# Gate and up columns of a feed-forward in five chunks of 440 instead of six of 352

### Which function is being tuned?

```python
def _L0_xattn_ref(x, cond, Wq, bq, Wkv, bkv, Wp, bp):
    ...
    q = _fq_sym(q, axis=-1); k = _fq_sym(k, axis=-1); v = _fq_sym(v, axis=2)
    attn = jnp.einsum('bhqd,bhkd->bhqk', q, k)
    attn = jax.nn.softmax(attn.astype(jnp.float32), axis=-1)
    attn = _fq_unsigned(attn, axis=-1)
    out = jnp.einsum('bhqk,bhkd->bhqd', attn, v)
    ...
    return out @ Wp + bp

def _moe_forward(...):
    ...
    for e in range(E):
        gu = x @ gate_up_proj[e].T
        gate, up = (gu[:, :I_MOE], gu[:, I_MOE:])
        cur = jax.nn.silu(gate) * up @ down_proj[e].T
        out = out + cur * combine[:, e:e + 1]
    out = out + jax.nn.sigmoid(x @ shared_gate_w.T) * shared   # shared: the same with 704 features

x = x + jnp.tanh(g_xattn[0]) * _L0_xattn_ref(_layernorm(x), ctx_2048, ...)
x = x + jnp.tanh(g_ffn[0]) * _L0_ffn_ref(_layernorm(x), ...)
```

### Which lines change?

The chunk is 440 columns, so five chunks hold the 2112 features, the last with 352. A chunk's borders no longer fall on an expert's, and `gate_chunk` makes one operation per expert that a chunk touches. The chunks take positions s = 8, 10, 12, 14 and 0 of the next tile (six chunks went on to s = 2 and 4 before). The third, fourth and fifth group of `turn_h` move from s = 5, 6, 8 to 2, 5, 6, with their copies, and `down`, in ten pieces at s = 4, 5, 6, 7, 8, 9 to 13, goes in six, at s = 3, 4, 5, 6, 7 and the last at s = 2 of the tile after. `acc_all` keeps two tiles instead of 16.

```diff
-CHUNK = 2 * I_MOE
-CHUNKS = FEATS // CHUNK
+CHUNK = 5 * I_MOE // 2
+CHUNKS = -(-FEATS // CHUNK)
...
-        acc_all = sb("acc_all", [P, TILES, HEADS], F32)
+        acc_all = sb("acc_all", [P, 2, HEADS], F32)
...
             if s >= 8:
                 return t - 1, (s - 8) // 2
-            if s < 4:
-                return t - 2, 4 + s // 2
+            if s < 2:
+                return t - 2, CHUNKS - 1
             return -1, 0
+
+        def span_of(c):
+
+            return CHUNK * c, min(CHUNK * (c + 1), FEATS)
...
             def gate_chunk(n, c):
 
                 pool.wait_ge(s_gr, CHUNKS * n + c + 1)
-                for e, a, b in ([(2 * c, 0, I_MOE), (2 * c + 1, I_MOE, CHUNK)] if 2 * c < EXPERTS
-                                else [(EXPERTS, 0, CHUNK)]):
-                    chain.inc(pool.tensor_scalar(th[:, a:b], th[:, a:b], 1.0, comb[:, e:e + 1], ALU.add, ALU.mult))
+                lo, hi = span_of(c)
+                for e in range(EXPERTS + 1):
+                    a = max(lo, I_MOE * e) - lo
+                    b = (min(hi, I_MOE * (e + 1)) if e < EXPERTS else hi) - lo
+                    if a < b:
+                        chain.inc(pool.tensor_scalar(th[:, a:b], th[:, a:b], 1.0, comb[:, e:e + 1], ALU.add,
+                                                     ALU.mult))
...
@@ ScalarE, attend @@
+                    if s == 2 and real(t - 2):
+                        copy_h(t - 2, 2)
                     if s == 5 and real(t - 2):
-                        copy_h(t - 2, 2)
+                        copy_h(t - 2, 3)
                     if s == 6 and real(t - 2):
-                        copy_h(t - 2, 3)
+                        copy_h(t - 2, 4)
...
-                    if s == 9 and real(t - 2):
-                        copy_h(t - 2, 4)
...
@@ TensorE, turn_att, turn_xn2, turn_h @@
-                wait(pe, s_hc, len(GROUPS) * (n - 1) + 2)
+                wait(pe, s_hc, len(GROUPS) * (n - 1) + 3)
...
-                wait(pe, s_hc, len(GROUPS) * (n - 1) + 4)
+                wait(pe, s_hc, len(GROUPS) * n)
...
-                if g == 2 and real(n + 1):
+                if g == 3 and real(n + 1):
                     pe.wait_ge(s_x1, n + 2)
-                if g == 4 and real(n + 1):
-                    pe.wait_ge(s_lc, n + 2)
...
@@ TensorE, attend @@
-                    if s == 3 and real(n):
-                        make_up(n, c)
                     if 0 <= U - LAG < UNITS:
                         times_v(U - LAG, 0)
...
+                    if s == 2 and back:
+                        turn_h(t - 2, 2)
+                    if s == 2 and real(t - 3):
+                        down(t - 3, 14, BLOCKS)
+                    if s == 3 and back:
+                        down(t - 2, 0, 2)
                     if s == 4 and back:
-                        down(t - 2, 0, 3)
+                        down(t - 2, 2, 4)
                     if s == 5 and back:
-                        turn_h(t - 2, 2)
+                        turn_h(t - 2, 3)
                     if s == 6 and back:
-                        turn_h(t - 2, 3)
+                        turn_h(t - 2, 4)
                     if s == 7 and back:
-                        down(t - 2, 8, 11)
+                        down(t - 2, 10, 14)
...
-                    if s % 2 == 1 and s != 3 and real(n):
+                    if s % 2 == 1 and real(n):
                         make_up(n, c)
...
                     if s == 5 and back:
-                        down(t - 2, 3, 6)
+                        down(t - 2, 4, 7)
...
                     if s == 6 and back:
-                        down(t - 2, 6, 8)
+                        down(t - 2, 7, 10)
...
-                    if s == 8 and back:
-                        turn_h(t - 2, 4)
-                        down(t - 2, 11, 12)
-                    if 9 <= s <= 13 and back:
-                        down(t - 2, s + 3, s + 4)
```

More of the change, by code:

```diff
@@ L522, in gate_chunk @@
                 pool.wait_ge(s_gr, CHUNKS * n + c + 1)
-                for e, a, b in ([(2 * c, 0, I_MOE), (2 * c + 1, I_MOE, CHUNK)] if 2 * c < EXPERTS
-                                else [(EXPERTS, 0, CHUNK)]):
-                    chain.inc(pool.tensor_scalar(th[:, a:b], th[:, a:b], 1.0, comb[:, e:e + 1], ALU.add, ALU.mult))
+                lo, hi = span_of(c)
[5 more added lines that the diff above has]
+                                                     ALU.mult))
                 pool.wait_ge(s_pool, chain.k)
                 wait(pool, s_h, CHUNKS * n + c)
-                pool.tensor_tensor(ga[:, :], th[:, :], gate[:, :], ALU.mult).then_inc(s_ga, 1)
+                pool.tensor_tensor(ga[:, 0:hi - lo], th[:, 0:hi - lo], gate[:, 0:hi - lo], ALU.mult).then_inc(s_ga, 1)
             def make_bias(U):
@@ L660, in exp_row @@
                 act.activation(E[U % 4][:, :], S[U % 2], ACT.Exp, bias=bias[:, U % 4:U % 4 + 1],
-                               scale=s_all[:, t, s:s + 1], accum_out=acc_all[:, t, s:s + 1]).then_inc(s_ex, 1)
+                               scale=s_all[:, t, s:s + 1], accum_out=acc_all[:, t % 2, s:s + 1]).then_inc(s_ex, 1)
             def copy_att(n):
@@ L679, in read_gate @@
                 act.wait_ge(s_gm, CHUNKS * n + c + 1)
-                act.activation(th[:, :], FG[:, 0:CHUNK], ACT.Tanh, scale=0.5)
-                act.activation(gate[:, :], FG[:, 0:CHUNK], ACT.Copy).then_inc(s_gr, 1)
+                lo, hi = span_of(c)
+                made = FG[:, 0:hi - lo]
+                act.activation(th[:, 0:hi - lo], made, ACT.Tanh, scale=0.5)
+                act.activation(gate[:, 0:hi - lo], made, ACT.Copy).then_inc(s_gr, 1)
             def copy_h(n, g):
@@ L837, in invert_sums @@
                 dve.wait_ge(s_ex, HEADS * (n + 1))
-                chain.inc(dve.reciprocal(rinv, acc_all[:, n, :]))
+                chain.inc(dve.reciprocal(rinv, acc_all[:, n % 2, :]))
             def normalise_att(n):
@@ L885, in h_chunk @@
                     wait(dve, s_ht, len(GROUPS) * n)
-                dve.tensor_tensor(h_rows[:, CHUNK * c:CHUNK * (c + 1)], ga[:, :], FU[:, 0:CHUNK],
-                                  ALU.mult).then_inc(s_h, 1)
+                lo, hi = span_of(c)
+                dve.tensor_tensor(h_rows[:, lo:hi], ga[:, 0:hi - lo], FU[:, 0:hi - lo], ALU.mult).then_inc(s_h, 1)
             def attend(t):
@@ L1085, in make_gate @@
                     pe.wait_ge(s_gw, 16 * N_GW)
+                lo, hi = span_of(c)
                 for m in range(CH):
-                    last = pe.matmul(FG[:, 0:CHUNK], xn2_t[:, bass.ts(m, P)],
-                                     gu_w[:, m, 0, CHUNK * c:CHUNK * (c + 1)], start=(m == 0), stop=(m == CH - 1))
+                    last = pe.matmul(FG[:, 0:hi - lo], xn2_t[:, bass.ts(m, P)], gu_w[:, m, 0, lo:hi],
+                                     start=(m == 0), stop=(m == CH - 1))
                 last.then_inc(s_gm, 1)
@@ L1093, in make_up @@
                 wait(pe, s_h, CHUNKS * n + c)
+                lo, hi = span_of(c)
                 for m in range(CH):
-                    last = pe.matmul(FU[:, 0:CHUNK], xn2_t[:, bass.ts(m, P)],
-                                     gu_w[:, m, 1, CHUNK * c:CHUNK * (c + 1)], start=(m == 0), stop=(m == CH - 1))
+                    last = pe.matmul(FU[:, 0:hi - lo], xn2_t[:, bass.ts(m, P)], gu_w[:, m, 1, lo:hi],
+                                     start=(m == 0), stop=(m == CH - 1))
                 last.then_inc(s_um, 1)
```

### What did one profiled run look like?

The page is one execution under the profiler, slowest core; times in us unless marked ns, Lnnn a source line. Parts: engine busy times, 40 slices in busy tenths (PEclk is TensorE's granted clock), DMA queues, the critical chain, the costliest instruction groups (busy, mean ns, idle before and its releaser), DMA issues.

```text
span 967.9 us, 21313 instructions
## 1 busy us (share of the span) xinstructions
PE 859.5 (89%) x7504; PEld 507.1 (52%) x7504; DVE 793.9 (82%) x1531; ACT 731.8 (76%) x964; POOL 414.5 (43%) x877
## 2 busy tenths in 40 slices
PE   6754777899999999999999999999999999999978
PEld 5642454445555555554555555555555555555555
DVE  5995999898989888888888898979898988888611
ACT  3564778787978787888788888878787879787822
POOL 4994553343344343424343434344334334343442
PEclk9986887699999999999999999999999999999999
DMA  5953897999999999999999999999999999999910
GB/s 188 256 122 77 162 183 129 169 176 182 176 176 179 176 169 189 171 173 180 176 172 176 173 191 174 170 173 180 176 177 172 184 184 168 186 172 174 176 30 12
DMA packets 589211, 160.44 MB, mean 166 GB/s; under 512 B 576304, under 2 KB 588080, under 8 KB 589104
## 3 DMA queue, kind: packets, MB, share of 16 engines
q1 hardware_dynamic: 584448, 151.86, 90.5%
q10 hardware_dynamic: 4656, 7.22, 2.4%
HBM read 14.30 MB, written 2.10 MB: 17 GB/s over the span
## 4 chain that ended last, share of the span: by engine, by line
PE 52%; DVE 17%; DMA 13%; issue 8%; POOL 7%; ACT 2%; SPq 1%; DVEq 0%; POOLq 0%; ACTq 0%
DVE kept L830 12%; PE OB L1124 11%; PE X L1024 10%; PE OB L1041 9%; PE FG L1087 8%; PE FU L1095 7%; DMA turns<-early 7%; DMA turns<-ints 5%; PE FT L1111 2%; POOL ints L444 1%; POOL ints L443 1%; POOL turns L442 1%; PE FT L1059 1%; POOL turns L430 1%; ACT h_both L688 1%
## 5 line engine op out<-in xcount | busy, mean ns | idle before, releaser
L830 DVE CUSTOM_DVE_ANT_0 kept<-X,zero,mx 128x1024 f32<-128x1024 f32 x256 | 328.2, 1282 | 44.7 <-DVE mx L830 27.3
L830 DVE CUSTOM_DVE_ANT_0 kept<-X,zero 128x1024 f32<-128x1024 f32 x256 | 312.2, 1219 | 18.7 <-PE X L1024 11.0
L660 ACT ACTIVATE ints<-kept,bias,s_all 128x2048 uint16<-128x2048 f32 x128 | 268.2, 2095 | 48.4 <-POOL bias L533 44.9
L660 ACT ACTIVATE early<-kept,bias,s_all 128x2048 uint16<-128x2048 f32 x128 | 267.8, 2092 | 29.0 <-POOL bias L533 22.3
L533 POOL TENSOR_SCALAR bias<-mx,nsq_all 128x1 f32<-128x1 f32 x256 | 67.8, 265 | 388.5 <-DVE mx L830 383.9
L1024 PE MATMUL X<-k_cols,q_swap 64*128 64x512 bf16 x512 | 203.9, 399 | 28.8 <-DVE mx L830 28.4
L1024 PE MATMUL X<-k_cols,q_cols 64*128 64x512 bf16 x512 | 203.7, 399 | 26.8 <-DVE mx L830 20.4
L1041 PEld LDWEIGHTS OB<-v_rows,turns 128*128 128x128 f16 x4096 | 137.8, 96 | 142.3 <-issue 110.2
L1041 PE MATMUL OB<-v_rows,turns 128*128 128x16 bf16 x4096 | 183.5, 171 | 15.6 <-DMA turns<-early 10.5
L1124 PE MATMUL OB<-d_w,h_both 128*128 128x256 f32 (+1 forms) x544 | 153.7, 400 | 0.0
L1095 PE MATMUL FU<-gu_w,xn_t 128*128 128x352 f32 x384 | 138.1, 482 | 3.5 <-DVE h_both L886 3.5
(11 more groups left out here) (131 smaller groups left out, 857.0 us busy)
## 6 DMA issues: line engine op xcount, KB each, us to landing
k_cols<-q_swap SPq DMA_DIRECT2D x32, 128.0 KB, 3.7
q_swap<-q_cols SPq DMA_DIRECT2D x32, 128.0 KB, 2.8
turns<-ints SPq DMA_TRANSPOSE x256, 3.3
turns<-early SPq DMA_TRANSPOSE x256, 3.4
gu_w<-in_w_gate ACTq DMA_DIRECT2D x4, 528.0 KB, 4.5
gu_w<-in_w_up ACTq DMA_DIRECT2D x4, 528.0 KB, 4.8
xr<-in_ctx SPq DMA_DIRECT2D x16, 128.0 KB, 4.3
h_both<-in_x ACTq DMA_DIRECT2D x4, 512.0 KB, 4.6
```

Source lines behind the costliest of these rows:

```text
L660: act.activation(E[U % 4][:, :], S[U % 2], ACT.Exp, bias=bias[:, U % 4:U % 4 + 1], scale=s_all[:, t, s:s + 1], accum_out=acc_all[:, t, s:s ...
L830: dve.tensor_tensor_reduce(out=S[U % 2][:, HALF * half:HALF * (half + 1)], in0=X[half][:, :], in1=zero[:, :].broadcast_to([P, HALF]), scal ...
```

### How long did it take before?

| what | before |
|---|---|
| median of 3 runs | 970.87 us |
| profiled execution, its own time | 969.7 us |
| span of its profile | 967.9 us |
| TensorE matmul busy | 859.5 us (89%), 7504 matmuls |
| VectorE busy | 793.9 us (82%) |
| ScalarE busy | 731.8 us (76%) |
| GpSimd busy | 414.5 us (43%) |
| gate and up matmuls, 352 columns | 768 of 478 to 482 ns, 274.6 us |
| VectorE copies of score halves | 512 of 1219 to 1282 ns, 640.4 us |
| ScalarE gate reads, L680 | 96 of 445 ns |
| GpSimd product L528 | 96 of 935 ns |
| DMA transposes, issue to landing | 512, median 3.3 to 3.4 us |

### Faster or slower?

New time over old: 1.032, so slower.

| | before | after |
|---|---|---|
| median | 969.29 us (966.75 to 977.07, 4 runs) | 1001.26 us (994.84 to 1005.74, 4 runs) |
| ratio, 95% interval | | 1.032 (1.0283 to 1.0358) |
| profiled execution, its own time; span | 969.7; 967.9 us | 994.84; 993.0 us |
| matmuls | 7504 | 7376 |
| one tile of 16 units, mean of 11 | 50.89 us | 52.46 us |

What follows compares the result with a forecast made beforehand. It took TensorE and VectorE in turns as the limit; fewer matmul groups would save 0.7 us a tile, 11 us over 16 tiles with the last tile's chain unchanged, so 970.9 less 11 gives 960 us, between 947 and 974.

Steps and rivals of the forecast that it cites:

- Six groups of matmuls fewer save 1.0 us a tile, of which about 0.7 counts: TensorE per tile: down from ten groups to six, gate and up twelve to ten; 0.3 to 1.1 us expected.
- TensorE and VectorE take turns at setting the pace: Steady stretch, 50.9 us a tile: scores waited 60.1 us for VectorE's copies, copies 12.7 us for scores; neither alone limits.
- GpSimd gains operations, but it has room: GpSimd, per chunk: more operations like the one of 0.415 us, with no cost counted for them.
- the way to a slower kernel: GpSimd's chunk work delays the next bias, positions 5 to 7 lose time; 0.8 us a tile, 984 us; slower chance 0.11.
- In positions 9 to 13 VectorE takes over as the limit, so not all counts: Positions 9 to 13, where most removed groups lie: VectorE becomes the limit, so not all of 1.0 us counts.
- The figures of 2.7 to 3.2 us for VectorE: Positions 9 to 13: VectorE's need per unit, set against about 3.05 us for TensorE.
- Positions 6 and 7 get heavier on TensorE; at worst positions 5 to 7 each lose half a microsecond: TensorE: 6 and 7 heavier, 4 lighter; in the slower case turns and down blocks crowd 5 to 7.

### Why was the prediction wrong?

Forecast was 960 us with 52% for a gain; measured was 1001.26 us, 3.2% slower.

**The main cause.** The wider chunk lengthened one link of a chain between in-order engines: GpSimd's weighting and product of a chunk grew from 1.8 to 2.3 us, VectorE stood still ahead of the first h product of a tile for 1.36 us instead of 0.87, and the score copies behind it came later in four of five chunks. Measured from the first score copy of one unit to that of the next, the four stretches of a tile that hold these h products grew by 1.87 us. With GpSimd's work per chunk cut back to its old length (part of the weighting left out) the kernel took 983.92 us, 17 us less than the changed kernel; VectorE's wait was back at 0.87 us and 1.46 of the 1.87 us were gone. With VectorE's h product placed half a unit later, and nothing left out, it took 984.52 us. In the kernel before, one more GpSimd operation of 1.09 us per chunk gave 1041.46 us.

**A second cause** of 0.67 us a tile: four down blocks stand ahead of the router's matmul on TensorE at position 7, where three stood before, and three at position 6 instead of two, and VectorE waits for the logits for 1.83 us instead of 1.13. With the four blocks of position 7 moved behind the router the kernel took 974.24 us; that takes away the older part of the wait as well, so its 27 us are more than the change had cost there, some 11 us. With h half a unit later and the four blocks behind the router, it took 965.98 us against 970.26 us for the kernel before measured beside it. Those 4 us are not the gain of five chunks: the kernel before still has its own wait at the router, of 1.13 us a tile.

Step by step:

- *Six groups of matmuls fewer save 1.0 us a tile, of which about 0.7 counts.* A down group of six took 1.48 us from start to start, before and after, so the cost per matmul and group that this rests on held in that one pair of groups. In the eleven stretches outside the router and the h products of chunks 0 to 3 the tile became 0.98 us shorter. That it comes so near to 1.0 is luck in part: 0.35 of it lies where VectorE's h product of the sixth chunk fell away, and 0.31 between unit 0 and 1. No run shows what the saved groups alone are worth. Whatever its source, the gain was outweighed.
- *TensorE and VectorE take turns at setting the pace.* Incomplete. The waits that were read, of scores for copies and of copies for scores, are those inside the score loop. VectorE's waits for the logits (1.13 us a tile) and ahead of the first h product (0.87 us) stood in the same trace, both on the path, and were not put in the sum.
- *GpSimd gains operations, but it has room.* This is the step that failed: the added GpSimd work was put at nothing in the sum. Busy 43% of the span says that it could do more work, not that it may finish later. Its work on a chunk cannot start before the bias of the same turn, and VectorE cannot pass the product; from the start of the bias to the start of the h product it was 2.28 us before and 2.79 after. The prediction did name longer GpSimd work as part of the way to a slower kernel, with a growth from 1.8 to 2.4 us that was near the measured one (1.84 to 2.34), and held it for unlikely. But it saw it hold back the bias of the next unit, and not the h product. The bias was indeed late, yet moving only VectorE's h product brought 17 us back with the bias still behind the product.
- *In positions 9 to 13 VectorE takes over as the limit, so not all counts.* TensorE works on these positions while VectorE goes through units 11 to 15. The stretches from unit 12 to 13 and from 14 to 15 took 2.61 us before and 2.61 and 2.62 after, so the saved groups indeed gave nothing back there. The figures of 2.7 to 3.2 us for VectorE left its waits out: 11 to 12 took 4.01 us before and 4.58 after.
- *Positions 6 and 7 get heavier on TensorE; at worst positions 5 to 7 each lose half a microsecond.* They did not lose each: the stretches that go with 5 and 6, from unit 7 to 9, became 0.27 us shorter together. The one that goes with 7 lost 0.67 us, because a short matmul that VectorE waits for stands behind the blocks in the queue.
- *The clock* was in no step. The changed kernel had six falls of the granted clock between 200 and 930 us where the one before had two; with one more GpSimd operation per chunk in the kernel before there were nine. With GpSimd's work in the changed kernel cut back to its old length there was one, and with only h later or only the four blocks moved there were two, so the extra falls need both waits and are not GpSimd's alone. Three stretches of the changed kernel's trace (columns: busy time and count of TensorE, weight loads, VectorE, ScalarE, GpSimd; granted clock; DMA):

```profile
606.00:610.00 4.00, 2.39 (x16) 0.85 (x15) 2.47 (x6) 3.38 (x3) 1.96 (x4) 1.00 1.01 192
610.00:614.00 4.00, 4.00 (x24) 1.51 (x22) 2.23 (x4) 3.40 (x6) 2.52 (x5) 0.57 0.60 125
614.00:618.00 4.00, 3.94 (x42) 1.98 (x39) 3.82 (x6) 2.30 (x3) 0.26 (x1) 1.00 0.58 134
```

  TensorE had been idle for 1.61 us, and then four matmuls that take 1.72 us took 3.11. In the stretch from unit 13 to 14 that is 0.30 us a tile on average, within the 1.87 us above. TensorE's 1.61 us of idle time was a wait for VectorE's score copy, which stood behind the h product.

What stays open: the spans of the two profiled executions differ by 25 us and the medians by 32. The tiles account for the 25. The profiled execution of the changed kernel was its shortest, at 994.84 us with a mean granted clock of 0.957; the other three took 1001.13 to 1005.74 us at 0.945 to 0.947. The 7 us go with a lower clock, then, but what lowered it there is not shown.

### What carries over to other kernels?

Between engines that work in order, a longer instruction costs by when its result is due, not by how busy its engine is: follow each result from the start of the last thing it waits for to the engine that stands still for it, and add the growth on that path to the forecast, until the waiting engine has other work placed ahead. Here 0.5 us more GpSimd work made the stretch with a tile's first h product 0.57 us longer, and 105 us more of it in all made the old kernel 73 us slower. Wider tiles save fixed costs on the engine that streams them and lengthen the hops of a dependent chain. The Trainium skill, Perfetto Trace Analysis, Optimizing Scalar/DVE Operations, says it the other way round: where Scalar or Vector are not saturated but cause bubbles on other engines, breaking up instructions may let work finish sooner. Here GpSimd was in that part (42% busy, 17% of the chain of waits), and its wider product ended later; no run broke an instruction up. Before moving work in a queue, look at what short result stands behind it (here a matmul of nine columns, worth 27 us).

### What did the runs show of the hardware?

- GpSimd took 560 ns for 352 columns of "plus 1.0, times a column of scalars", two operations in one instruction, and 1094 ns for the same 352 columns of "times 1.0" alone. The single operation was the slower one; why stays open.
- GpSimd's weighting took 338, 412 and 557 to 560 ns for 88, 176 and 352 columns: from these about 0.26 us once and 0.8 ns per column, so in the weighting the third piece (about 0.26 us, an estimate) costs more than the 88 added columns (about 0.07 us).
- The product of 440 columns took 1135 ns on GpSimd and 612 ns on VectorE (there with one operand from PSUM). The Trainium skill, GPSIMD Engine Reference, Engine selection, gives GpSimd about two times VectorE's time for operations with two inputs; the trace has 1.85.
- In the kernel with five chunks and the old positions the granted clock fell to its lower level in every tile between 200 and 930 us. In one such tile TensorE had been busy 2.74 of 5.00 us, and the clock was then 0.54 on average over 7.5 us. The tile took 54.62 us instead of 50.89; 2.72 us of that growth lie in the single stretch from unit 6 to 7.
